# Picking the chosen expert's output with predicated copies instead of weighted products and adds

**Profile.** The page is one execution under the profiler, slowest core; times in us unless marked ns, Lnnn a source line. Parts: engine busy times, 40 slices in busy tenths (PEclk is TensorE's granted clock), DMA queues, the critical chain, the costliest instruction groups (busy, mean ns, idle before and its releaser), DMA issues.

```text
span 661.4 us, 10684 instructions
## 1 busy us (share of the span) xinstructions
PE 577.5 (87%) x3268; PEld 395.7 (60%) x3268; DVE 561.0 (85%) x1064; ACT 360.0 (54%) x595; POOL 442.8 (67%) x436
## 2 busy tenths in 40 slices
PE   3777799998999999898999999899999989887865
PEld 2445375756757575666757475676657566555544
DVE  3266789999999999999899999999998999997872
ACT  1545684755646475664647475564647566454230
POOL 6464536769586876859587776958687680917356
PEclk9999999999999999999999999999999999998898
DMA  5741313040323214031322304032231400000000
GB/s 153 207 144 29 116 43 103 17 113 30 87 72 85 74 25 134 0 104 54 87 71 58 100 16 118 25 87 71 71 88 32 127 3 14 1 16 1 16 17 16
DMA packets 32889, 43.42 MB, mean 66 GB/s; under 512 B 24423, under 2 KB 24679, under 8 KB 32871
## 3 DMA queue, kind: packets, MB, share of 16 engines
q0 software_dynamic: 10240, 37.76, 19.9%
q1 hardware_dynamic: 22630, 5.43, 3.5%
HBM read 38.98 MB, written 4.19 MB: 65 GB/s over the span
## 4 chain that ended last, share of the span: by engine, by line
POOL 31%; PE 25%; issue 20%; DVE 19%; ACT 3%; DMA 2%; POOLq 1%; DVEq 0%
POOL window L419 15%; PE bank L1002 5%; POOL add L446 4%; POOL add L448 4%; DVE scaled L736 4%; POOL rstd L435 3%; PE bank L1050 3%; PE bank L972 3%; PE bank L948 3%; PE bank L982 2%; DVE normed L739 2%; POOL key_lo L461 2%; DVE normed L738 2%; PE bank L1091 2%; DVE query_lo L713 2%
## 5 line engine op out<-in xcount | busy, mean ns | idle before, releaser
L419 POOL DMA_INDIRECT window<-in_emb,start x128 | 140.7, 1100 | 41.7 <-issue 39.7
L1002 PE MATMUL bank<-down_hi,act_hi 128*128 128x512 f32 x256 | 108.7, 425 | 22.8 <-DVE picked L751 22.2
L435 POOL TENSOR_TENSOR rstd<-variance,minus_half 128x8 f32<-128x8 f32 x32 | 53.9, 1686 | 96.7 <-DVE variance L730 96.7
L501 ACT ACTIVATE window_t<-bank 128x512 f32<-128x512 f32 (+1 forms) x156 | 87.4, 594 | 33.5 <-PE bank L972 33.4
L1002 PE MATMUL bank<-down_hi,act_lo 128*128 128x512 f32 x256 | 101.9, 398 | 0.0
L1002 PE MATMUL bank<-down_lo,act_hi 128*128 128x512 f32 x256 | 101.7, 397 | 0.0
L972 PE MATMUL bank<-ident,window 128*128 128x128 f32 (+1 forms) x640 | 93.3, 279 | 6.7 <-DMA window<-in_emb,start 3.7
L751 DVE TENSOR_TENSOR picked<-bank,weight 128x512 f32<-128x512 f32 x128 | 86.7, 688 | 12.5 <-PE bank L1002 7.8
L446 POOL TENSOR_TENSOR add<-picked 128x512 f32<-128x512 f32 x64 | 88.4, 1381 | 7.9 <-DVE picked L751 7.9
L972 PEld LDWEIGHTS bank<-ident,window 128*128 128x128 f32 (+1 forms) x640 | 75.8, 144 | 21.7 <-DMA window<-in_emb,start 4.4
L1002 PEld LDWEIGHTS bank<-down_hi,act_hi 128*128 128x128 f32 x256 | 48.5, 190 | 53.0 <-issue 38.4
(11 more groups left out here) (148 smaller groups left out, 1165.7 us busy)
## 6 DMA issues: line engine op xcount, KB each, us to landing
out_h<-result SPq DMA_DIRECT2D x16, 256.0 KB
window<-in_emb,start POOLq DMA_INDIRECT x128, 3.9
picked<-in_wd SPq DMA_DIRECT2D x2, 256.0 KB
picked<-in_bd SPq DMA_DIRECT2D x16, 2.0 KB
picked<-in_conv_w SPq DMA_DIRECT2D x1, 144.0 KB
conv_wt<-in_conv_w SPq DMA_DIRECT2D x1, 128.0 KB
picked<-in_w SPq DMA_DIRECT2D x2, 64.0 KB
x_rows<-in_x SPq DMA_DIRECT2D x1, 64.0 KB, 1.9
```

The lines of the kernel that those rows point to most:

```text
L419: eng.indirect_dma_start(out=window[:, t, 0:WINDOW], out_offset=None, in_=emb, in_offset=bass.IndirectOffsetOnAxis(ap=start8[:, t:t + 1], ...
L435: G.tensor_tensor(rstd[s][:, :], variance[s][:, :], minus_half[:, :], ALU.pow)\
L501: S.activation(window_t[0:rows, k, half * HALF:(half + 1) * HALF], bank[BANK_OF[job]][0:rows, :], ACT.Copy).then_inc(free[BANK_OF[job]], 1)
L1002: last = T.matmul(bank[b][:, :], a[:, k, cols], w[:, k, :], start=(k == 0 and n == 0), stop=(k == 1 and n == 2))
```

**Starting point.**

| | before |
|---|---|
| time, median of 3 runs | 665.26 us (664.68 to 666.9) |
| span of the profiled execution, first to last instruction | 661.4 us |
| TensorE (PE) busy | 577.5 us, 87% |
| VectorE (DVE) busy | 561.0 us, 85% |
| GpSimd (POOL) busy | 442.8 us, 67% |
| ScalarE (ACT) busy | 360.0 us, 54% |
| mean granted TensorE clock | 0.988 |

**Reference program.**

```python
# x: token ids (64, 256); E = 8 experts, C = 64 channels, HID = 256
h = tok(x)                        # 9 rows of emb around each id, convolved to 64 channels
h = h + attn(layernorm(h))        # phases of keys and queries, cumulative sum, 64 channels

def ffn(x):                       # h = h + ffn(layernorm(h))
    xf = x.reshape(-1, 64)
    H = gelu(xf @ W1 + b1)                       # 256 hidden
    probs = softmax(H @ Wg + bg)                 # 8 experts
    assign = argmax(probs)
    out = zeros_like(xf)
    for e in range(8):
        y = H @ Wd[e] + bd[e]
        out = out + where(assign == e, probs[:, e:e+1] * y, 0.0)
    return out
```

**Modification.** TensorE now computes a bank for two tiles at once, but only four of the eight experts (2 x 4 x 64 = 512 columns): the upper four into bank 6, the lower four into bank 7. The expert's number is coded so that three bits of it say which half to take three times over. ScalarE copies the upper four out of bank 6 into SBUF; VectorE lays the lower four over them with a copy under a predicate (the first bit). When all four pairs are there, two more predicated copies within SBUF leave two experts and then one. GpSimd adds the bias, multiplies by the probability and adds the residual. The bias comes from one product with a one-hot matrix in place of two with the weights, with the high and the low part of the bias in the two halves of its rows; ScalarE copies it out. The buffers `weight`, `weight_parts`, `add4`, `add2`, `expert_out` and `base` go, and the new ones are laid over the scratch buffer that held the weighted products.

```diff
-    3: [..., ("weights_ch", 3), ...],
+    3: [..., ("chosen_ch", 3), ...],
-    6: [..., ("expert0", 3), ("expert2", 3), ("expert4", 3), ("expert6", 3)],
-    7: [..., ("expert1", 3), ("expert3", 3), ("expert5", 3), ("expert7", 3)],
+    6: [..., ("upper0", 3), ("upper1", 3), ("upper2", 3), ("upper3", 3)],
+    7: [..., ("lower0", 3), ("lower1", 3), ("lower2", 3), ("lower3", 3)],
...
# GpSimd
-            G.iota(priority[:, :], pattern=[[-1, EXPERTS]], base=EXPERTS, ...)
+            G.iota(priority[:, :], pattern=[[-1, EXPERTS]], base=2 * EXPERTS - 1, ...)
+            for n in range(3):
+                G.memset(bit[:, n:n + 1], EXPERTS >> n + 1)
...
                 if ffn:
-                    add_pair(0)
-                    add_pair(1)
-                if ffn:
-                    add_pair(2)
-                    add_pair(3)
-                    G.tensor_tensor(result[:, :, :], expert_out[:, :, :], base[:, :, :], ALU.add)
+                    eng.wait_ge(one_left, g + 1)
+                    G.tensor_tensor(biased[:, :, :], picked[:, :, 3 * D:4 * D], expert_bias[:, :, :], ALU.add)
+                    G.tensor_tensor(weighted[:, :, :], biased[:, :, :], over_last(top_prob[:, :], D), ALU.mult)
+                    G.tensor_tensor(result[:, :, :], weighted[:, :, :], tiles_of(h_all, g), ALU.add)
...
# ScalarE
+                def keep_upper(pair):
+                    if ffn:
+                        if pair == 0 and (not isinstance(g, int) or g > 0):
+                            eng.wait_ge(biased_ready, g)
+                        wait_full(eng, f"upper{pair}", i)
+                        S.activation(picked[:, 2 * pair:2 * pair + 2, :],
+                                     bank[6][:, :].rearrange("p (t c) -> p t c", t=2), ACT.Copy)
-                later_windows(6, 7, 8, 9)
+                later_windows(6, 7)
+                keep_upper(0)
+                later_windows(8, 9)
...
+                keep_upper(1)
...
+                if ffn:
+                    wait_full(eng, "down_bias", i)
+                    S.activation(expert_bias[:, :, :], bank[2][:, :]..., ACT.Copy)
+                keep_upper(2)
...
+                keep_upper(3)
                 square(1, i)
...
# VectorE
-            def expert(eng, t, i):
-                V.tensor_tensor(picked[:, t, :]..., bank[BANK_OF[job]]..., over_last(weight[:, t, :], D), ALU.mult)
+            def keep_lower(eng, pair, i):
+                two = slice(2 * pair, 2 * pair + 2)
+                if pair == 0:
+                    eng.wait_ge(at_bit_ready, g + 1)
+                wait_taken(eng, f"upper{pair}", i)
+                wait_full(eng, f"lower{pair}", i)
+                V.copy_predicated(picked[:, two, :], over_last(at_bit[:, 0, two], 4 * D),
+                                  bank[7][:, :].rearrange("p (t c) -> p t c", t=2))
+            def keep_one(eng, i):
+                wait_taken(eng, "lower3", i)
+                V.copy_predicated(picked[:, :, 2 * D:4 * D], over_last(at_bit[:, 1, :], 2 * D),
+                                  picked[:, :, 0:2 * D])
+                V.copy_predicated(picked[:, :, 3 * D:4 * D], over_last(at_bit[:, 2, :], D),
+                                  picked[:, :, 2 * D:3 * D])
...
-                    V.tensor_tensor(weight[:, :, :], chosen[:, :, :], over_last(top_prob[:, :], EXPERTS), ALU.mult)
-                    chain(V.tensor_copy(weight_parts[:, 0, :, :].bitcast(fp32r), weight[:, :, :]))
-                    V.tensor_tensor(weight_parts[:, 1, :, :], weight[:, :, :], weight_parts[:, 0, :, :], ALU.subtract)
+                    V.tensor_tensor(at_bit[:, :, :], first[:, :]..., over_last(bit[:, :], GT), ALU.bitwise_and)
-                picks(0)
-                picks(1, 2)
+                picks(0)
-                    V.tensor_tensor(base[:, :, :], tiles_of(h_all, g), bank[2][:, :]..., ALU.add)
-                picks(3, 4)
+                picks(1)
-                picks(5)
+                picks(2)
-                picks(6)
+                picks(3)
+                if ffn:
+                    keep_one(eng, i)
                 if conv and not early(i):
                     norm_variance(1, ln)
-                picks(7)
...
# TensorE
-            def expert(t, i):
-                for k in range(2):
-                    for n, (a, w) in enumerate(products):
-                        last = T.matmul(bank[b][:, :], a[:, k, cols], w[:, k, :], ...)
+            def expert(n, i):
+                pair, lower = divmod(n, 2)
+                of = slice(0, 4 * D) if lower else slice(4 * D, 8 * D)
+                for t in range(2):
+                    cols = slice((2 * pair + t) * P, (2 * pair + t + 1) * P)
+                    for k in range(2):
+                        for m, (a, w) in enumerate(products):
+                            last = T.matmul(bank[b][:, t * 4 * D:(t + 1) * 4 * D], a[:, k, cols], w[:, k, of], ...)
...
-                    T.transpose(bank[3][:, 0:P], weight_parts[:, :, :, :]..., ident[:, :])
+                    T.transpose(bank[3][:, 0:P], chosen[:, :, :, :]..., ident[:, :])
-                    T.matmul(bank[2][:, :], weight_ch[:, :], down_b_hi[:, :], start=True, stop=False)
-                    T.matmul(bank[2][:, :], weight_ch[:, :], down_b_lo[:, :], start=False, stop=True)
+                    T.matmul(bank[2][:, :], chosen_ch[:, :], down_b[:, :], start=True, stop=True)
```

More of the change, by code:

```diff
@@ L121, in build @@
         priority = sb("priority", [P, EXPERTS])
+        bit = sb("bit", [P, 3], int32)
         edge_ids = sb("edge_ids", [P, 2 * EDGE])
@@ L188, in build @@
         ranked = sb("ranked", [P, GT, EXPERTS])
-        first = sb("first", [P, GT])
-        chosen = sb("chosen", [P, GT, EXPERTS])
+        first = sb("first", [P, GT], int32)
+        at_bit = sb("at_bit", [P, 3, GT], int32)
+        chosen = sb("chosen", [P, 2, GT, EXPERTS])
         exps = sb("exps", [P, GT, EXPERTS])
@@ L193, in build @@
         top_prob = sb("top_prob", [P, GT])
[L194 to L202, removed]
-            .rearrange("p (k o) -> p k o", k=KSIZE)
[L204 to L212, removed]
+        chosen_ch = sb("chosen_ch", [P, P], fp32r)
+        scratch = sb("scratch", [P, GT, EXPERTS * D])
+        down_raw = scratch[:, 0:2, :]
+        down_b_raw = scratch[:, 2, :]
+        norm = scratch[:, 3, 0:3 * P]
+        conv_rows = scratch[0:D, 4:6, :].rearrange("p t c -> p (t c)")[:, 0:KSIZE * D]\
+            .rearrange("p (k o) -> p k o", k=KSIZE)
+        edge_diff = scratch[0:D, 6, 0:KSIZE * 2 * EDGE].rearrange("p (k e) -> p k e", k=KSIZE)
+        x_start_f = scratch[:, 6, 2 * P:2 * P + TILES]
+        kq_raw = scratch[:, 7, 0:P]
+        up_raw = scratch[:, 7, P:P + HIDDEN]
+        x_float = scratch[:, 7, P + HIDDEN:2 * P + HIDDEN]
+        picked = scratch[:, 0:4, :].rearrange("p a c -> p (a c)").rearrange("p (t c) -> p t c", t=GT)
+        expert_bias, biased, weighted = (scratch[:, n, :].rearrange("p (t d) -> p t d", t=GT) for n in range(4, 7))
         result = sb("result", [P, GT, D])
@@ L253, in build @@
         split_ready = sem("split_ready")
-        expert_sum = sem("expert_sum")
         ranked_ready = sem("ranked_ready")
         exps_ready = sem("exps_ready")
-        weight_split = sem("weight_split")
-        weight_ready = sem("weight_ready")
+        chosen_ready = sem("chosen_ready")
+        at_bit_ready = sem("at_bit_ready")
+        top_prob_ready = sem("top_prob_ready")
+        pairs_left = sem("pairs_left")
+        one_left = sem("one_left")
+        biased_ready = sem("biased_ready")
+        weighted_ready = sem("weighted_ready")
         result_ready = sem("result_ready")
@@ L310, in wait_taken, with count @@
             eng.wait_ge(free[BANK_OF[job]], jobs_before(job, i, groups) + 1)
+        def count(eng, n):
+            if not isinstance(n, int):
+                eng.compute_val(n)
         def tiles_of(ap, g):
@@ L395, in _ @@
                    allow_small_or_imprecise_dtypes=True).then_inc(s_const, 1)
-            G.iota(priority[:, :], pattern=[[-1, EXPERTS]], base=EXPERTS, channel_multiplier=0,
+            G.iota(priority[:, :], pattern=[[-1, EXPERTS]], base=2 * EXPERTS - 1, channel_multiplier=0,
                    allow_small_or_imprecise_dtypes=True).then_inc(s_const, 1)
@@ L440, in body @@
                 g = i - LAG_FFN
[L441 to L451, removed]
                 if more:
@@ L468, in body @@
                 if ffn:
-                    add_pair(2)
-                    add_pair(3)
-                    chain.end()
-                    eng.wait_ge(expert_sum, g + 1)
                     wait_taken(eng, "down_bias", i)
+                    eng.wait_ge(top_prob_ready, g + 1)
+                    eng.wait_ge(one_left, g + 1)
+                    G.tensor_tensor(biased[:, :, :], picked[:, :, 3 * D:4 * D], expert_bias[:, :, :], ALU.add)\
+                        .then_inc(biased_ready, 1)
+                    eng.wait_ge(biased_ready, g + 1)
```

(92 more changed lines are left out.)

33 lines of the change are left out of this document (13 added, 20 removed).

**After the run.** New time over old: 1.054, so slower.

The changed kernel takes 701.75 us (median of 4 runs, 700.49 to 703.43) against 664.97 us before: a ratio of 1.054, 95% interval 1.051 to 1.057. It is slower by 37 us. The profiled execution took 701.21 us with a span of 699.1 us; the mean granted TensorE clock fell from 0.988 to 0.956.

The account below looks back on a forecast made before the run. The prediction took TensorE, 35.0 of 37.7 us busy per group, as the limit once VectorE fell to about 32 us. Getting back 1.2 to 2.4 us of idle time over 16 groups saves 20 to 38 us, likeliest 29: 636 us, range 612 to 660.

Parts of the forecast that it names:

- its sum for VectorE: VectorE per group: loses 6.2 us, gains about 4.8 us of predicated copies, query_lo gives back 1 to 2 us; about 32 us.
- TensorE becomes the limit, and only its waits can go: TensorE per group: of 37.7 - 35.0 = 2.7 us idle, 1.2 to 2.4 us come back.
- the prediction's likeliest turn: One group of 1,024 tokens, 37.7 us before, in the likeliest case of 29 us saved over 16 groups.
- The slow way that the prediction named: VectorE pays 9.6 us for 6.2 us lost, ScalarE empties bank 6 late: 1.5 us more per group, 689 us; slower 0.10.

**Why the prediction was wrong.**

The prediction said 636 us, and the kernel took 701.75 us. Its forecasts of the work were right in the main; the step from less work to less time failed.

**What held.** It put VectorE's busy time at about 32 us per turn, down from 34.75 us: it is 31.5 us. It priced a predicated copy at the rate of the product it replaces, 0.69 us per 512 columns: 0.74 us out of PSUM, 1.34 us for 1,024 columns in SBUF. It held that halving the matmuls' width costs at most 0.5 us per turn: with that part alone added to the kernel before, the time was 666.56 us, a ratio of 1.000. It expected 1 to 2 us per turn back from the two subtractions `query_lo`, which it took GpSimd to have slowed: they fell from 4.59 to 1.41 us, more than that. What it left out went the other way: the three steps of the norm, from the first start to the last end, went from 3.5 to 4.75 us. That its sum for VectorE came out is therefore in part luck.

**What failed.** The step was "TensorE becomes the limit, and only its waits can go". The waits did not only go. TensorE's wait for a bank, 22.2 us before, went: all waits ahead of the first expert matmuls are 1.6 us now. But its wait for the norm of the convolution's output rose from 14.7 to 54.4 us. Busy time per turn does not bound the changed kernel: TensorE is busy 36.4 of 40.9 us. What does is a chain across four engines with fixed orders: residual copy (ScalarE), mean and variance (VectorE), inverse root (GpSimd), three norm steps (VectorE), transposes (TensorE). The change put work of two engines on it.

**The main cause** is where the new work runs. GpSimd's three finishing operations (bias, probability, residual) start the moment the inverse root is done, which is the moment the norm starts, and the norm's three steps take 1.77, 1.15 and 1.77 us beside them. With these operations held back until the norm was done, and nothing else changed, the steps took 0.69, 0.43 and 0.69 us and the kernel 650.37 us: 51 us less. The two predicated copies within SBUF, which VectorE does ahead of the norm's variance, are the smaller part by that measure: with the variance put first the kernel took 689.5 us, 12 us less. With both moves it took 630.88 us, 5.2% below the kernel before.

What the moves give back is not the same as what the change added. The kernel before had part of the collision already, with norm steps of 1.79, 0.85 and 0.82 us. Against it the path from the residual to the norm grew by 2.6 us through the copies and by 1.2 us through the slower steps, and it lost 1.6 us at its start.

With both moves TensorE is busy 34.7 of 35.3 us in a turn, so there it is the limit that the prediction expected, and the prediction's likeliest turn was 37.7 - 1.8 = 35.9 us. That the times agree within 5 us is in part luck, for that kernel's norm also ends earlier after the residual (8.6 us) than in the kernel before (10.5 us), which the prediction did not count on.

Among the kernels with the new data path, the time follows the two waits of TensorE together:

| kernel | residual to norm, us | TensorE's wait for the norm, us in all | for the logits, us in all | time, us |
|---|---|---|---|---|
| before | 10.5 | 14.7 | 1.0 | 665 |
| changed | 12.7 | 54.4 | none | 702 |
| changed, variance first | 11.3 | 40.8 | none | 690 |
| changed, GpSimd held back | 9.8 | 17.5 | 1.3 | 650 |
| changed, both | 8.6 | 7.3 | 1.3 | 631 |
| changed, the copies within SBUF in the next turn | 7.5 | 0.7 | 43.3 | 692 |

The kernel before stands outside this order, since it waits 22.2 us more for the expert banks. The last row shows that a short path to the norm is not enough.

**The second price** is TensorE's clock, which the prediction did not count. Behind the 4.1 us of standing still the granted clock was 0.53 for 3.3 us. If TensorE's work sets the time there, that loses 3.3 x 0.47 = 1.55 us per turn, an estimate of about 20 us over the 13 turns in which TensorE waited long. An account by rows: 39.7 us more of waiting for the norm, 20 us of slow clock, 20.6 us less of waiting for the banks, 39 us in sum; measured 37 us. No run separates the clock from the wait, and the two do not move in step: with the variance first the wait was shorter, 40.8 us, and the mean clock lower, 0.944 instead of 0.956.

**The slow way that the prediction named** (predicated copies at half the product's rate, bank 6 emptied late by ScalarE) is not what happened. The copies out of PSUM took 0.74 us, and all waits ahead of the first expert matmuls sum to 1.6 us.

**Collision as such.** The Trainium skill, page "SBUF — State Buffer", section "Who interferes with whom", says that a VectorE instruction with both inputs in SBUF contends with a GpSimd instruction that reads SBUF, that casts can enter a mode that contends too, and that an instruction with at most one SBUF input outside such modes does not. The traces agree: the scaling with two SBUF inputs went from 0.69 to 1.77 us and the cast from 0.43 to 1.15 us, while two score masks with one input in PSUM took 1.01 us beside GpSimd (with its operations held back) and 1.01 us without it (in the changed kernel). The prediction counted this collision only where it went away.

**What stays open.** Moving the collision is not always a cure. With the SBUF copies put into the next turn, behind the masks, the norm was free and the kernel still took 691.53 us, for GpSimd then fell on the splitting of the activations and TensorE waited 43.3 us for the logits. How much of that is the collision and how much the copies' own 2.1 us ahead of the splitting was not separated; with GpSimd held back but the copies in their place the collision fell on the splitting too, and that wait was 1.3 us. Holding back GpSimd's later adds in the kernel before made it slower, 676.04 us: the norm's steps became short, and TensorE waited 19.9 us for the logits. No other order of the kernel before was tried, so it is not shown that the old data path could not reach 631 us.

**What to carry to other kernels.**

When work is moved between engines, ask of each new operation what it will run beside, and what waits on that, before its busy time is added up: a GpSimd operation that is ready at the same event as a VectorE step on the critical chain will sit on that step every turn. Read from the timeline which chain of engines sets the length of a turn: here VectorE was busy 3.2 us less and GpSimd 9.9 us less, and the turn was 3.2 us longer, because the path to one norm had grown by 2.2 us and the granted clock fell behind the longer wait. When a change that saves work comes out slower, look first for a wait that has grown, and move the new work's start by one semaphore before giving the change up.

**What the runs showed of the hardware.**

A predicated copy costs little more than an ordinary product (688 ns for 128x512): 742 ns for 128x512 out of PSUM, 745 ns for 128x512 and 1,343 ns for 128x1024 within SBUF. Ninety-six matmuls of 256 columns took the place of forty-eight of 512 without measurable cost (ratio 1.000, 0.9985 to 1.0013), though each has its own weight load, recorded at 0.19 us, which is longer than the 0.12 us from the start of one such matmul to the next.
